# A graph attention layer on eight cores: adjacency tiles in pairs of 1 MB, constants as columns, and a new order around the maxima and the tail

## The chip, the cores and the metric

The kernel runs on the 8 cores of one Trainium2 chip. Each core computes 1024 of the 8192 rows of the output; the cores exchange nothing. The time is that of the slowest core, in microseconds of the device.

## The reference

x is [8192, 128] float32, adj is [8192, 8192] int32 with zeros and ones, W is [128, 128], and a1, a2, gamma and beta have 128 entries.

```
Wh = x @ W.T;  si = Wh @ a1;  sj = Wh @ a2
e = leaky_relu(si[:, None] + sj[None, :], 0.2)
alpha = softmax(where(adj == 0, -1e9, e), axis=1)      # 0 where a row has no neighbour
agg = alpha @ Wh
out = layer_norm(x + elu(agg)) * gamma + beta          # over the 128 features, eps 1e-5
```

## The kernel before

**What is computed.** The leaky sum makes the softmax weight of a pair a maximum of two products of a row's and a column's factor. So the kernel forms, for 128 columns j at a time (a tile), the weight block wgt = min(max(p(i), g(j)), adj bits) in one VectorE instruction of 128 x 1024 (L575), and TensorE multiplies it with the column's features, scaled by a factor q(j), plus q(j) itself as 129th column (L287). The sums, 8 blocks of 128 rows x 129 columns, stay in PSUM (acc) over all 64 tiles. A float32 product is recorded as two passes, so a tile has 16 of them. W is applied after the aggregation, to the normalised sums.

**Stages.** The factors are taken relative to the greatest column score known so far. There are three stages (tiles 0 to 15, 16 to 39, 40 to 63); at the start of the second and the third the maximum over more columns is formed, p is made anew in the other of p_one and p_two, and ScalarE rescales acc. A maximum takes part_max on VectorE (L537, all scores known), column_max on TensorE (L293, spreads the 128 partial maxima to every partition), whole_max on VectorE (L545), then gaps and rises (L550, L558), leaky and drops, and exponentials on ScalarE. MAX_AT = {10: 1, 34: 2} says when: part_max ahead of tile 11 and 35, column_max on TensorE ahead of its tile 12 and 36 (L363), whole_max on VectorE ahead of tile 13 and 37.

**Head.** VectorE scores the rows' own 8 blocks (own_score, L517, in two halves) and column groups of 4 blocks (score, L529). TensorE spreads the own scores over all partitions (spread, L282, two halves) and ScalarE copies them (L472); then come the first maximum and the first exponentials. In between TensorE runs products of zeros (warm, L275), which only keep it busy, and clears acc (L269).

**Loads.** SyncE issues every DMA, in the order of loads_of(): 16 loads of x (4 blocks, 258 KB), the adjacency tiles, 512 KB each, into a ring of 20 buffers, and, behind tile 40, load_tail: the projection matrix and gamma and beta, each broadcast to 128 partitions. A load into a used buffer waits until VectorE is done with its tile. The last 12 tiles are loaded in two parts, 640 columns first ("b"), then 384 ("c"), so that blocks 0 to 4 of the output can end before blocks 5 to 7. VectorE may be up to 12 tiles (SLOTS) ahead of TensorE. X_AT says ahead of which tiles further groups of x are loaded and scored.

**Tail.** The output's blocks are taken in four parts, (0,1,2), (3,4), (5,6) and (7). For each: ScalarE copies the sums out of PSUM (take_sums, L444), VectorE inverts the denominators (invert), TensorE transposes (turn, L331), ScalarE copies (take_turned, L451), TensorE projects (L343), ScalarE forms exponential and positive part (L459, L465), VectorE adds, takes statistics, centres and scales (L610 to L654), GpSimd raises the variance to -1/2 (L719), and SyncE stores. The order of all of it is written out by hand, once for each engine:

```
for b in range(4):            # TensorE, after the wide end tiles
    end_block(b)
turn(0); end_block(4); project(0)
# end tiles of blocks 5 to 7, with turn(1) behind the second, project(1) behind the fourth
end_block(5); end_block(6); end_block(7); turn(2); turn(3); project(2); project(3)

take_turned(1); take_sums(2); exponential(1); positive(1); take_sums(3)   # ScalarE, middle
```

An engine does its list in order, so take_sums(2), which waits for block 6, holds exponential(1).

Of the kernel before, what the change touches and what calls it, by code (L numbers as in the profile page):

```python
# [7 lines left out]
I32 = mybir.dt.int32  # L8
# [31 lines left out]
FIRST_GROUPS = STAGES[0][1] // XB  # L40
X_AT = {0: 4, 2: 5, 4: 6, 6: 7, 8: 8, 10: 9, 14: 10, 18: 11, 22: 12, 26: 13, 30: 14, 34: 15}
MAX_AT = {10: 1, 34: 2}


def loads_of():

    order = [f"x{n}" for n in range(FIRST_GROUPS)] + ["a0"]
    for t in range(1, NT - ENDS):
        if t - 1 in X_AT:
            order.append(f"x{X_AT[t - 1]}")  # L50
        order.append(f"a{t}")
        if t == 40:
            order.append("tail")
    for c in range(len(SPANS)):
        order += [f"{'bc'[c]}{t}" for t in range(NT - ENDS, NT)]
    return order
# [14 lines left out]

def gat_kernel(nc, x_flat, adj_t, a_and_w, w_t, gamma, beta, out):

    ctx = ExitStack()
    with ctx:
# [18 lines left out]
        aw_sb = sb("aw_sb", [P, 2 + D])  # L94
        wt_sb = sb("wt_sb", [P, D])
        gamma_sb = sb("gamma_sb", [P, D])
        beta_sb = sb("beta_sb", [P, D])
        ident = sb("ident", [P, P])
# [24 lines left out]
        v1_row, v2_row = (work[:, n, :] for n in range(2))  # L123
        v_ps = p_two[:, 0:2 * D]

        def max_ps_of(s):
# [9 lines left out]
        tail_loaded = sem("tail_loaded")  # L136
        adj_loaded = [sem(f"adj_loaded{k}") for k in range(BUFS)]
        late_loaded = [sem(f'late_loaded{k}') for k in range(ENDS)]
# [68 lines left out]
        def end_sem(t, c):  # L207

            return adj_loaded[t % BUFS] if c == 0 else late_loaded[t - (NT - ENDS)]

# [7 lines left out]
        def _(sp):  # L218
# [6 lines left out]
            def load_adj(t):  # L225
                if t >= BUFS:

                    sp.wait_ge(e_ready, t - BUFS + 1)
                sp.dma_start(adj_sb[:, t % BUFS, :], adj_t[t, :, :]).then_inc(adj_loaded[t % BUFS], 16)

            def load_end(t, c):

                if c == 0:

                    sp.wait_ge(e_ready, t - BUFS + 1)
                sp.dma_start(adj_sb[:, t % BUFS, span(c)], adj_t[t, :, span(c)]).then_inc(end_sem(t, c), 16)

            def load_tail():
                sp.dma_start(wt_sb[:, :], w_t).then_inc(tail_loaded, 16)
                sp.dma_start(gamma_sb[:, :], gamma.partition_broadcast(P)).then_inc(tail_loaded, 16)  # L240
                sp.dma_start(beta_sb[:, :], beta.partition_broadcast(P)).then_inc(tail_loaded, 16)

# [23 lines left out]
        def _(pe):  # L266
# [23 lines left out]
            def column_max(s):  # L290
# [3 lines left out]
                                 start=True, stop=True).then_inc(max_done, 1)  # L294

            def tile(t):
                if t > 0:
                    pe.wait_ge(e_ready, t + 1)
                pe.wait_ge(scaled, t + 1)
                for b in range(OWN):  # L300
                    if t == 0 and b % (OWN // 2) == 0:

                        pe.wait_ge(half_ready, b // (OWN // 2) + 1)
                    if t == STAGES[stage_of(t)][0] > 0:

                        pe.wait_ge(rescaled, (stage_of(t) - 1) * OWN + PARTS[part_of(b)][1])
                    mm = product(t, b)
                    if t + 1 == STAGES[stage_of(t)][1] and b + 1 == PARTS[part_of(b)][1] < OWN:
                        mm.then_inc(part_used, 1)
                mm.then_inc(used, 1)  # L310

            def end_block(b):
                for t in range(NT - BY_BLOCK, NT):
                    mm = product(t, b)
                mm.then_inc(block_done, 1)

# [17 lines left out]
            def project(k):  # L334
                b0, b1 = PARTS[k]

                pe.wait_ge(num_t_ready, k + 1)
                pe.wait_ge(tail_loaded, 16 * 3)
                if k in (1, 3):
# [14 lines left out]
            warm(4)  # L354
            spread(0)
            warm(2)
            spread(1)
            warm(2)
            column_max(0)
            warm(10)  # L360
            clear()
            for t in range(NT - ENDS):
                if t - 2 in MAX_AT:  # L363
                    column_max(MAX_AT[t - 2])
                tile(t)
# [4 lines left out]
            pe.wait_ge(end_ready, ENDS)  # L370
            for b in range(4):
                end_block(b)
            turn(0)
            end_block(4)
            project(0)
            for t in range(NT - ENDS, NT - BY_BLOCK):
                end_tile(t, 1)
                if t == NT - ENDS + 1:
                    turn(1)
                if t == NT - ENDS + 3:  # L380
                    project(1)
            pe.wait_ge(end_ready, 2 * ENDS)
            end_block(5)
            end_block(6)
            end_block(7)
            turn(2)
            turn(3)
            project(2)
# [3 lines left out]
        def _(act):  # L392
# [87 lines left out]
            for t in range(1, STAGES[0][1]):  # L480
                scale_tile(t)
            for s in (1, 2):
                t0, t1 = STAGES[s]
                factors(s)
                p_half(s, 0)
                p_half(s, 1)
                join(s)
                for t in range(t0, t0 + AHEAD):
                    scale_tile(t)
                rescale(s)  # L490
                for t in range(t0 + AHEAD, t1):
                    scale_tile(t)
# [6 lines left out]
            take_turned(1)  # L499
            take_sums(2)  # L500
            exponential(1)
            positive(1)
            take_sums(3)
            take_turned(2)
# [6 lines left out]
        def _(dve):  # L511
# [68 lines left out]
            def tile(t):  # L580
# [4 lines left out]
                if t == STAGES[s][0] > 0:  # L585
                    dve.wait_ge(g_ready, s + 1)
                    dve.wait_ge(p_ready, 2 * (s + 1))
                dve.wait_ge(adj_loaded[t % BUFS], 16 * (t // BUFS + 1))
                weights(t, slice(0, ROWS)).then_inc(e_ready, 1)

            def end_tile(t, c):

                dve.wait_ge(used, t - SLOTS + 1)
                dve.wait_ge(end_sem(t, c), 16 * (t // BUFS + 1) if c == 0 else 16)
                weights(t, span(c)).then_inc(end_ready, 1)
# [101 lines left out]

            dve.wait_ge(tail_loaded, 16 * 3)
            invert(0)
            for k in range(len(PARTS)):  # L700
                add_exponential(k)
                if k > 0:
                    scale(k - 1)
                add_positive(k)
                statistics(k)
                moments(k)
                variance(k)
                if k + 1 < len(PARTS):
                    invert(k + 1)
                centre(k)  # L710
# [22 lines left out]
def build_program(nc):  # L733
# [4 lines left out]
    x_flat = given("x_flat", [NT * P * DB])  # L738
    adj_t = given("adj_t", [NT, P, ROWS], I32)
    a_and_w = given("a_and_w", [D, 2 + D])  # L740
    w_t = given("w_t", [D, D])
    gamma, beta = (given(name, [D]) for name in ("gamma", "beta"))
    out = nc.dram_tensor("out", [ROWS, D], F32, kind="ExternalOutput").ap()
    gat_kernel(nc, x_flat, adj_t, a_and_w, w_t, gamma, beta, out)

# [31 lines left out]
```

## Time and profile before

| what | value |
|---|---|
| median of 3 runs | 158.3 us (157.29 to 158.3) |
| the profiled execution | 158.32 us |
| its longest span, core 7 | 156.5 us |
| spans of the eight cores | 149.3 to 156.5 us |
| busy on core 7: TensorE, VectorE, ScalarE | 134.2, 114.2, 38.6 us |
| moved by DMA on core 7 | 38.76 MB, mean 248 GB/s |

The profile is one execution, taken on every core; where no core is named, a view is of core 7, the slowest. Times are microseconds from the core's first instruction. DVE is VectorE, ACT ScalarE, PE TensorE's products, SP SyncE, which only issues DMAs. A busy TensorE is not one at its peak, as its instructions overlap. An arrow names what an engine waited for: "wgt <- adj_sb" with DMA is VectorE waiting for an adjacency tile. The slices are 40 equal parts of the span, 3.9 us each; a digit is tenths, 9 is 90% or more.

### The profile page before, as it was taken

How to read it: one execution, taken by the hardware profiler on the slowest of the kernel's cores; microseconds unless marked ns; L12 is line 12 of the kernel's file. 1: busy time of each engine (PE TensorE's matmuls, PEld its weight loads, DVE VectorE, ACT ScalarE, POOL GpSimd, SP SyncE). 2: the span in 40 equal slices, each digit the busy share in tenths (PEclk: the TensorE clock that was granted, in tenths of full speed). 3: DMA queues.
4: the chain of work that ended last, by engine and by line, in shares of the span. 5: the costliest groups of instructions: out<-in, count | busy, mean ns of one | idle time of the engine just before them, and what ended most of it. 6: DMA issues, size and time to landing. Idle time of an engine off the chain costs nothing.

```text
span 156.5 us, 2929 instructions; the slowest of 8 cores (149.3 to 156.5 us)
## 1 busy us (share of the span) xinstructions
PE 134.2 (86%) x1103; PEld 127.9 (82%) x1103; DVE 114.2 (73%) x296; ACT 38.6 (25%) x126; POOL 4.0 (3%) x12
## 2 busy tenths in 40 slices
PE   5829899999989999999999996999999179999500
PEld 2615799999979999999999986999999179999400
DVE  0585899994999887968875918796687598061893
ACT  3015920000259900000000689100000000341520
POOL 2000000000000000000000000000000000011111
PEclk9995999999999999999999999999999956999955
DMA  6799999999999999999995499999999970000111
GB/s 99 214 303 327 311 327 315 326 341 330 351 312 302 316 320 352 342 314 320 327 338 162 109 308 324 372 309 197 286 316 310 270 282 33 0 0 4 50 34 50
DMA packets 14926, 38.76 MB, mean 248 GB/s; under 512 B 1600, under 2 KB 4672, under 8 KB 14912
## 3 DMA queue, kind: packets, MB, share of 16 engines
q1 hardware_dynamic: 14912, 38.58, 78.3%
q8 instruction: 9, 0.15, 0.3%
q14 instruction: 5, 0.04, 0.1%
HBM read 38.04 MB, written 0.52 MB: 246 GB/s over the span
## 4 chain that ended last, share of the span: by engine, by line
PE 52%; DMA 21%; DVE 16%; issue 5%; ACT 2%; POOL 1%; SPq 1%; POOLq 0%; DVEq 0%; ACTq 0%
PE acc L287 47%; DMA adj_sb<-adj_t 21%; DVE wgt L575 6%; DVE junk L529 3%; PE acc L275 2%; DVE agg L558 1%; DVE junk L517 1%; DVE work L654 1%; ACT work L459 1%; PE p_one L282 1%; PE p_two L343 1%; ACT p_one L396 1%; DVE stats L627 1%; DVE top L545 1%; PE p_two L351 1%
## 5 line engine op out<-in xcount | busy, mean ns | idle before, releaser
L287 PE MATMUL acc<-x_sb,wgt 128*128 128x129 f32 x896 | 105.9, 280 | 6.9 <-DVE wgt L575 6.7
L287 PEld LDWEIGHTS acc<-x_sb,wgt 128*128 128x128 f32 x896 | 103.9, 196 | 8.2 <-DVE wgt L575 7.8
L575 DVE SCALAR_TENSOR_TENSOR wgt<-p_one,g_cols,adj_sb 128x1024 f32<-128x1024 f32 (+3 forms) x53 | 52.4, 1020 | 11.9 <-DMA adj_sb<-adj_t 11.0
L575 DVE SCALAR_TENSOR_TENSOR wgt<-p_two,g_cols,adj_sb 128x1024 f32<-128x1024 f32 x24 | 30.3, 1281 | 5.1 <-DMA adj_sb<-adj_t 5.0
L437 ACT ACTIVATE x_sb<-x_sb,q_cols 128x128 f32<-128x128 f32 x56 | 16.9, 414 | 0.1
L287 PE MATMUL acc<-own_scaled,wgt 128*128 128x129 f32 x128 | 14.7, 276 | 0.6 <-DVE wgt L575 0.6
L287 PEld LDWEIGHTS acc<-own_scaled,wgt 128*128 128x128 f32 x128 | 14.5, 192 | 0.8 <-DVE wgt L575 0.8
L529 DVE CUSTOM_DVE_ANT_0 junk<-x_sb,work 128x128 f32<-128x128 f32 x64 | 14.6, 289 | 0.3 <-DVE wgt L575 0.3
L403 ACT ACTIVATE g_cols<-gap 128x24 f32<-128x24 f32 (+1 forms) x3 | 0.6, 215 | 49.3 <-DVE gap L550 49.3
L444 ACT COPY sums<-acc 128x258 f32<-128x258 f32 (+2 forms) x4 | 1.5, 375 | 41.0 <-PE acc L287 41.0
L275 PE MATMUL acc<-zeros 128*128 128x387 bf16 x25 | 7.9, 474 | 1.9 <-POOL zeros L727 1.9
L610 DVE SCALAR_TENSOR_TENSOR work<-work,x_sb 128x256 f32<-128x256 f32 (+2 forms) x4 | 1.7, 426 | 7.7 <-ACT work L459 7.7
L275 PEld LDWEIGHTS acc<-zeros 128*128 128x128 bf16 x25 | 3.4, 138 | 4.6 <-issue 2.6
L719 POOL TENSOR_TENSOR rstd<-var_eps,minus_half 128x2 f32<-128x2 f32 (+2 forms) x4 | 2.9, 716 | 149.4 <-DVE var_eps L638 149.4
L517 DVE CUSTOM_DVE_ANT_0 junk<-x_sb,work 128x128 f32<-128x128 f32 x8 | 1.8, 287 | 5.7 <-ACT work L469 5.7
L529 DVE DVE_READ_ACCUMULATOR2_ANT s_cols<- 128x1 f32 x64 | 5.5, 85 | 0.0
L282 PEld LDWEIGHTS p_one<-ident,si_cols 128*128 128x128 f32 x16 | 1.9, 189 | 4.3 <-DVE si_cols L517 4.3
L282 PE MATMUL p_one<-ident,si_cols 128*128 128x128 f32 x16 | 2.3, 288 | 3.5 <-DVE si_cols L517 3.5
L431 ACT ACTIVATE acc<-acc,shrink 128x129 f32<-128x129 f32 x16 | 4.3, 358 | 1.3 <-PE acc L287 1.3
L545 DVE TENSOR_REDUCE top<-p_two 128x1 f32<-128x128 f32 x2 | 0.6, 291 | 4.2 <-PE p_two L293 4.2
L396 ACT ACTIVATE p_one<-agg 128x512 f32<-128x512 f32 x4 | 2.4, 597 | 3.3 <-DVE agg L558 3.3
L558 DVE TENSOR_SCALAR agg<-si_sb,top 128x512 f32<-128x512 f32 x6 | 2.9, 482 | 0.0
(54 smaller groups left out, 44.7 us busy)
## 6 DMA issues: line engine op xcount, KB each, us to landing
adj_sb<-adj_t SPq DMA_DIRECT2D x52, 512.0 KB, 17.7
x_sb<-x_flat SPq DMA_DIRECT2D x16, 258.0 KB, 15.1
adj_sb<-adj_t SPq DMA_DIRECT2D x12, 320.0 KB, 17.4
adj_sb<-adj_t SPq DMA_DIRECT2D x12, 192.0 KB, 11.7
out<-work SPq DMA_DIRECT2D x2, 128.0 KB, 1.8
out<-work SPq DMA_DIRECT2D x1, 192.0 KB, 2.1
aw_sb<-a_and_w SPq DMA_DIRECT2D x1, 65.0 KB, 2.2
wt_sb<-w_t SPq DMA_DIRECT2D x1, 64.0 KB, 14.4
```

The lines of the kernel that those rows point to most:

```text
L275: nc.tensor.matmul(acc[:, n % BANKS, 0:3 * DB], zeros[:, 0:P], zeros[:, :], start=True, stop=True, skip_group_check=True)
L282: mm = nc.tensor.matmul(p_one[:, b * P:(b + 1) * P], si_cols[:, b:b + 1].broadcast_to([P, P]), ident[:, :], start=True, stop=True)
L287: return nc.tensor.matmul(acc_of(b), wgt[:, t % SLOTS, b * P:(b + 1) * P], table_of(t), start=False, stop=t == NT - 1, skip_group_check=True)
L396: nc.scalar.activation((p_one, p_two)[s % 2][:, halves(h)], rise[:, halves(h)], ACT.Exp, scale=SLOPE - 1.0).then_inc(p_ready, 1)
L431: nc.scalar.activation(acc_of(b), acc_of(b), ACT.Copy, scale=shrink[:, s, b:b + 1]).then_inc(rescaled, 1)
L437: nc.scalar.activation(table_of(t)[:, 0:D], x_sb[:, t, 0:D], ACT.Copy, scale=q_cols[:, t:t + 1]).then_inc(scaled, 1)
L517: ins = nc.vector.tensor_tensor_reduce(junk[:, 2 + h, k, :], x_sb[:, b, 0:D], v1_row, 1.0, 0.0, ALU.mult, ALU.add, si_cols[:, b:b + 1])
L529: ins = nc.vector.tensor_tensor_reduce(junk[:, n % 2, k, :], x_sb[:, t, 0:D], v2_row, 1.0, 0.0, ALU.mult, ALU.add, s_cols[:, t:t + 1])
L545: nc.vector.reduce_max(top_of(s), max_ps_of(s), AX_X).then_inc(top_ready, 1)
L558: nc.vector.tensor_scalar(rise[:, halves(h)], si_sb[:, halves(h)], top_of(s), 0.0, ALU.add, ALU.max).then_inc(rise_ready, 1)
L575: return nc.vector.scalar_tensor_tensor(out=wgt[:, t % SLOTS, part], in0=(p_one, p_two)[s % 2][:, part], scalar=g_cols[:, t:t + 1], in1=ad ...
L719: nc.gpsimd.tensor_tensor(rstd[:, b0:b1], var_eps[:, b0:b1], minus_half[:, b0:b1], ALU.pow).then_inc(rstd_ready, 1)
```

## The change

Five things change.

1. Tiles 0 to 51 are laid out in pairs in HBM, [32, 128, 2, 1024], so that a partition's row of a pair is 8 KB in one piece. One DMA of 1 MB loads a pair, and waits for both its buffers. The last 12 tiles are loaded as before, in two parts each, out of rows that now lie 8 KB apart.
2. The projection matrix, gamma and beta are one array [128, 130], gamma and beta as columns. One load brings it, behind the pair of tiles 4 and 5. TensorE spreads the two columns over all partitions (widen_rows, ahead of its tile 8), ScalarE copies them to SBUF ahead of the second stage's factors.
3. In the head, the first column_max stands ahead of the second spread, with other numbers of warming products around. The later two stand one tile earlier on TensorE.
4. The groups 4 to 8 of x are loaded and scored one tile later, so that their loads fit between pairs.
5. In the tail, TensorE's transposes and projections are put between the products of a block, ScalarE forms part 1's exponential and positive part ahead of part 2's sums, and VectorE inverts the next part's denominators ahead of a part's statistics.

```diff
-X_AT = {0: 4, 2: 5, 4: 6, 6: 7, 8: 8, 10: 9, 14: 10, 18: 11, 22: 12, 26: 13, 30: 14, 34: 15}
+X_AT = {1: 4, 3: 5, 5: 6, 7: 7, 9: 8, 10: 9, 14: 10, 18: 11, 22: 12, 26: 13, 30: 14, 34: 15}
...
-    for t in range(1, NT - ENDS):
-        if t - 1 in X_AT:
-            order.append(f"x{X_AT[t - 1]}")
+    for t in range(2, NT - ENDS, 2):
+        for before in (t - 1, t):
+            if before in X_AT:
+                order.append(f"x{X_AT[before]}")
         order.append(f"a{t}")
-        if t == 40:
+        if t == 4:
             order.append("tail")
...
             def load_adj(t):
                 if t >= BUFS:
-                    sp.wait_ge(e_ready, t - BUFS + 1)
-                sp.dma_start(adj_sb[:, t % BUFS, :], adj_t[t, :, :]).then_inc(adj_loaded[t % BUFS], 16)
+                    sp.wait_ge(e_ready, t + 1 - BUFS + 1)
+                sp.dma_start(adj_sb[:, t % BUFS:t % BUFS + 2, :].rearrange("p a r -> p (a r)"),
+                             adj_t[t // 2, :, :, :].rearrange("p a r -> p (a r)")).then_inc(
+                    adj_loaded[t % BUFS // 2], 16)
...
-                sp.dma_start(adj_sb[:, t % BUFS, span(c)], adj_t[t, :, span(c)]).then_inc(end_sem(t, c), 16)
+                sp.dma_start(adj_sb[:, t % BUFS, span(c)], adj_t[t // 2, :, t % 2, span(c)]).then_inc(end_sem(t, c), 16)
 
             def load_tail():
-                sp.dma_start(wt_sb[:, :], w_t).then_inc(tail_loaded, 16)
-                sp.dma_start(gamma_sb[:, :], gamma.partition_broadcast(P)).then_inc(tail_loaded, 16)
-                sp.dma_start(beta_sb[:, :], beta.partition_broadcast(P)).then_inc(tail_loaded, 16)
+                sp.dma_start(wgb_sb[:, :], w_t_and_rows).then_inc(tail_loaded, 16)
...
+            def widen_rows():
+                pe.wait_ge(tail_loaded, 16)
+                for n in range(2):
+                    mm = nc.tensor.matmul(wide_ps[:, n * D:(n + 1) * D],
+                                          wgb_sb[:, D + n:D + n + 1].broadcast_to([P, P]), ident[:, :],
+                                          start=True, stop=True)
+                mm.then_inc(rows_wide, 1)
...
             spread(0)
+            warm(6)
+            column_max(0)
             warm(2)
             spread(1)
-            warm(2)
-            column_max(0)
-            warm(10)
+            warm(5)
             clear()
             for t in range(NT - ENDS):
-                if t - 2 in MAX_AT:
-                    column_max(MAX_AT[t - 2])
+                if t - 1 in MAX_AT:
+                    column_max(MAX_AT[t - 1])
+                if t == 8:
+                    widen_rows()
                 tile(t)
...
-            for b in range(4):
+            for b in range(3):
                 end_block(b)
+            end_block(3, 0, 4)
             turn(0)
-            end_block(4)
+            end_block(3, 4, BY_BLOCK)
+            end_block(4, 0, 2)
             project(0)
+            end_block(4, 2, BY_BLOCK)
             for t in range(NT - ENDS, NT - BY_BLOCK):
                 end_tile(t, 1)
+                if t == NT - ENDS:
+                    turn(1)
                 if t == NT - ENDS + 1:
-                    turn(1)
-                if t == NT - ENDS + 3:
                     project(1)
             pe.wait_ge(end_ready, 2 * ENDS)
             end_block(5)
             end_block(6)
-            end_block(7)
+            end_block(7, 0, 4)
             turn(2)
+            end_block(7, 4, BY_BLOCK)
             turn(3)
...
+            act.wait_ge(rows_wide, 1)
+            nc.scalar.copy(wide_sb[:, :, :].rearrange("p n k -> p (n k)"), wide_ps).then_inc(rows_ready, 1)
+            act.wait_ge(rows_ready, 1)
             for s in (1, 2):
...
             take_turned(1)
-            take_sums(2)
             exponential(1)
             positive(1)
+            take_sums(2)
             take_sums(3)
...
-                dve.wait_ge(adj_loaded[t % BUFS], 16 * (t // BUFS + 1))
+                dve.wait_ge(adj_loaded[t % BUFS // 2], 16 * (t // BUFS + 1))
...
                 add_positive(k)
+                if k + 1 < len(PARTS):
+                    invert(k + 1)
                 statistics(k)
                 moments(k)
                 variance(k)
-                if k + 1 < len(PARTS):
-                    invert(k + 1)
                 centre(k)
...
-        adj_t = rows.reshape(ROWS, NT, P).transpose(1, 2, 0)
+        adj_t = rows.reshape(ROWS, NT // 2, 2, P).transpose(1, 3, 2, 0)
```

## Rows read from the trace of the kernel before

**Rows 1.** Spans of two cores, us from first to last instruction, and mean granted TensorE clock.

```profile
core 5: 149.7 us, clock 0.969
...
core 7: 156.5 us, clock 0.943
```

**Rows 2.** The page, part 2, core 7: granted clock, DMA share, rate by slices.

```profile
PEclk9995999999999999999999999999999956999955
DMA  6799999999999999999995499999999970000111
GB/s 99 214 303 327 311 327 315 326 341 330 351 312 302 316 320 352 342 314 320 327 338 162 109 308 324 372 309 197 286 316 310 270 282 33 0 0 4 50 34 50
```

**Rows 3.** Stretches of core 7: length, busy us by engine, PEclk, DMA share, GB/s last.

```profile
49.00:80.00 31.00, 31.00 (x280) 31.00 (x279) 25.97 (x59) 5.76 (x20) 0.00 (x0) 1.00 1.00 327
80.00:94.00 14.00, 13.54 (x116) 12.93 (x114) 7.89 (x13) 6.50 (x23) 0.00 (x0) 1.00 0.71 214
94.00:104.00 10.00, 8.71 (x78) 8.71 (x79) 8.30 (x7) 4.55 (x16) 0.00 (x0) 1.00 1.00 349
104.00:112.00 8.00, 8.00 (x74) 8.00 (x73) 5.69 (x5) 0.00 (x0) 0.00 (x0) 1.00 0.96 234
112.00:123.00 11.00, 9.91 (x89) 9.72 (x88) 8.60 (x10) 0.00 (x0) 0.00 (x0) 1.00 0.99 294
```

**Rows 4.** Stretches of core 5, the same columns.

```profile
49.00:80.00 31.00, 31.00 (x278) 31.00 (x279) 27.41 (x61) 6.90 (x25) 0.00 (x0) 1.00 0.98 329
80.00:94.00 14.00, 13.94 (x121) 13.53 (x121) 9.38 (x14) 5.36 (x19) 0.00 (x0) 1.00 0.91 288
```

**Rows 5.** Timeline of core 7, SyncE's DMA issues: start us, us, what, count.

```profile
70.49 1.05 SPq L239 DMA_DIRECT2D wt_sb<-w_t  x1
...
74.32 17.38 SPq L229 DMA_DIRECT2D adj_sb<-adj_t  x11
```

**Rows 6.** Timeline of core 7, VectorE, 78 to 98 us: start, us, what, [idle before].

```profile
84.01 0.29 DVE L545 TENSOR_REDUCE top<-p_one 128x1 f32<-128x128 f32 x1 [2.65 <-PE p_one L293]
...
89.40 1.28 DVE L575 SCALAR_TENSOR_TENSOR wgt<-p_one,g_cols,adj_sb 128x1024 f32<-128x1024 f32 x1
93.96 1.28 DVE L575 SCALAR_TENSOR_TENSOR wgt<-p_one,g_cols,adj_sb 128x1024 f32<-128x1024 f32 x1 [3.28 <-DMA adj_sb<-adj_t]
```

**Rows 7.** Chain of waits of core 7 in order of time: start us, us, what.

```profile
45.73 38.02 PE acc L287 x336
...
136.25 0.67 PE p_two L343 x6
...
140.26 4.04 PE acc L287 x36
...
144.59 0.64 ACT work L459 x2
...
148.11 0.64 ACT work L459 x2
```

**Rows 8.** Timeline of core 7, TensorE, before its end blocks.

```profile
126.23 8.35 PE L287 MATMUL acc<-x_sb,wgt 128*128 128x129 f32 x48 [4.31 <-DVE wgt L575]
```

**Rows 9.** Timeline of core 5, TensorE: tile 1, and before the end blocks.

```profile
20.32 12.77 PE L287 MATMUL acc<-own_scaled,wgt 128*128 128x129 f32 x112 [1.23 <-DVE wgt L575]
...
122.09 5.63 PE L287 MATMUL acc<-x_sb,wgt 128*128 128x129 f32 x48 [1.00 <-DVE wgt L575]
```

**Rows 10.** The page, part 5: busy, mean ns of one | idle before, releaser.

```profile
L529 DVE CUSTOM_DVE_ANT_0 junk<-x_sb,work 128x128 f32<-128x128 f32 x64 | 14.6, 289 | 0.3 <-DVE wgt L575 0.3
L403 ACT ACTIVATE g_cols<-gap 128x24 f32<-128x24 f32 (+1 forms) x3 | 0.6, 215 | 49.3 <-DVE gap L550 49.3
```

**Rows 11.** Timeline of core 7, ScalarE, from 12 to 15 us.

```profile
12.32 0.59 ACT L472 COPY si_sb<-p_one 128x512 f32<-128x512 f32 x1 [3.86 <-PE p_one L282]
...
13.94 0.60 ACT L396 ACTIVATE p_one<-agg 128x512 f32<-128x512 f32 x1 [1.04 <-DVE agg L558]
```

**Rows 12.** The page, part 6: count, KB each, median us to landing.

```profile
adj_sb<-adj_t SPq DMA_DIRECT2D x52, 512.0 KB, 17.7
```

More of the change, by code:

```diff
@@ L69, in part_of, with gat_kernel @@
     return next(k for k, (b0, b1) in enumerate(PARTS) if b < b1)
-def gat_kernel(nc, x_flat, adj_t, a_and_w, w_t, gamma, beta, out):
+def gat_kernel(nc, x_flat, adj_t, a_and_w, w_t_and_rows, out):
     ctx = ExitStack()
@@ L94, in gat_kernel @@
         aw_sb = sb("aw_sb", [P, 2 + D])
-        wt_sb = sb("wt_sb", [P, D])
-        gamma_sb = sb("gamma_sb", [P, D])
-        beta_sb = sb("beta_sb", [P, D])
+        wgb_sb = sb("wgb_sb", [P, D + 2])
+        wide_sb = sb("wide_sb", [P, 2, D])
         ident = sb("ident", [P, P])
@@ L124, in gat_kernel @@
         v_ps = p_two[:, 0:2 * D]
+        wide_ps = p_two[:, 0:2 * D]
+        wt_sb = wgb_sb[:, 0:D]
+        gamma_sb, beta_sb = (wide_sb[:, n, :] for n in range(2))
         def max_ps_of(s):
@@ L136, in gat_kernel @@
         tail_loaded = sem("tail_loaded")
-        adj_loaded = [sem(f"adj_loaded{k}") for k in range(BUFS)]
+        rows_wide = sem("rows_wide")
+        rows_ready = sem("rows_ready")
+        adj_loaded = [sem(f"adj_loaded{k}") for k in range(BUFS // 2)]
+        early_loaded = [sem(f'early_loaded{k}') for k in range(ENDS)]
         late_loaded = [sem(f'late_loaded{k}') for k in range(ENDS)]
@@ L207, in end_sem @@
         def end_sem(t, c):
[L209 removed]
+            return (early_loaded, late_loaded)[c][t - (NT - ENDS)]
         def halves(h):
@@ L310, in tile, with end_block @@
                 mm.then_inc(used, 1)
[L312 to L315, printed above, removed]
+            def end_block(b, n0=0, n1=BY_BLOCK):
+                for n in range(n0, n1):
+                    mm = product(NT - BY_BLOCK + n, b)
+                if n1 == BY_BLOCK:
+                    mm.then_inc(block_done, 1)
             def end_tile(t, c):
@@ L337, in project @@
                 pe.wait_ge(num_t_ready, k + 1)
-                pe.wait_ge(tail_loaded, 16 * 3)
+                pe.wait_ge(tail_loaded, 16)
                 if k in (1, 3):
@@ L696, in _ @@
                     end_tile(t, c)
-            dve.wait_ge(tail_loaded, 16 * 3)
+            dve.wait_ge(rows_ready, 1)
             invert(0)
@@ L738, in build_program @@
     x_flat = given("x_flat", [NT * P * DB])
-    adj_t = given("adj_t", [NT, P, ROWS], I32)
+    adj_t = given("adj_t", [NT // 2, P, 2, ROWS], I32)
     a_and_w = given("a_and_w", [D, 2 + D])
-    w_t = given("w_t", [D, D])
-    gamma, beta = (given(name, [D]) for name in ("gamma", "beta"))
+    w_t_and_rows = given("w_t_and_rows", [D, D + 2])
     out = nc.dram_tensor("out", [ROWS, D], F32, kind="ExternalOutput").ap()
-    gat_kernel(nc, x_flat, adj_t, a_and_w, w_t, gamma, beta, out)
+    gat_kernel(nc, x_flat, adj_t, a_and_w, w_t_and_rows, out)
 def kernel(x, adj, L0_gnn_W_w, L0_gnn_a1, L0_gnn_a2, L0_gnn_gamma, L0_gnn_beta):
@@ L757 @@
         "a_and_w": np.concatenate([np.stack([np.asarray(L0_gnn_a1), np.asarray(L0_gnn_a2)], axis=1), w], axis=1),
-        "w_t": np.ascontiguousarray(w.T),
-        "gamma": np.ascontiguousarray(L0_gnn_gamma),
-        "beta": np.ascontiguousarray(L0_gnn_beta),
+        "w_t_and_rows": np.concatenate(
+            [w.T, np.stack([np.asarray(L0_gnn_gamma), np.asarray(L0_gnn_beta)], axis=1)], axis=1),
     }
```

2 lines of the change are left out of this document (1 added, 1 removed).

## The prediction, made before the changed kernel was run

> **What bounds the kernel now.** I read the spans first. Core 7 takes 156.5 us and core 5 149.7 us [rows 1]; they run one program on equal amounts of data, so whatever parts them is a wait. Then the slices of core 7: its DMA share is 9 tenths or more from the 3rd to the 32nd with one break, the 22nd and 23rd, where the rate falls from 338 to 162 and 109 GB/s; ten slices on, in the 33rd and 34th, the granted TensorE clock falls to 5 and 6 tenths [rows 2], which is the lower of its levels, 1.2 GHz, for most of these slices instead of 2.4. Then stretches: from 49 to 80 us core 7 gets 327 GB/s at a DMA share of 1.00, from 80 to 94 us 214 GB/s at 0.71 [rows 3]. Core 5 gets 329 and then 288 [rows 4]. So both have the break, and core 7 the deeper one.
>
> What makes it? The loads that follow are issued on time: SP issues the three tail loads (the projection matrix, and gamma and beta broadcast to 128 partitions) from 70.49 us and the next adjacency loads from 74.32 us [rows 5], yet VectorE, done with tile 40 (the first on p_one, 89.40 us), waits until 93.96 us for tile 41 [rows 6]. A load issued at 74.3 us that lands at 93.9 us was queued, not late, and what stood in the queue ahead of it were the tail loads. The share below 1 says that the DMA engines sat in those packets without moving bytes. That is my reading; the rows show the coincidence, not the cause.
>
> What it costs is read at the end of the loop. TensorE takes 38.02 us for 336 passes, 16 a tile, 1.81 us each tile [rows 7], about the pace at which adjacency and features arrive, so lost stream time is not won back: core 7's TensorE idles 4.31 us before 126.23 us [rows 8] and goes on at the lower clock; core 5's idles 1.00 us before 122.09 us [rows 9]. From there to the end core 5 needs 149.7 - 122.09 = 27.6 us, core 7 30.3 us.
>
> The profiled execution took 158.32 us, 1.8 us more than its longest span, and stands at the median of the runs (158.3 us); the sum is made against it.
>
> **The change, part by part.**
>
> *Tail loads.* Three loads of 64 KB become one of 66.5 KB, plain rows, issued after the pair 4/5. Core 7 lost (327 - 214) x 14 / 327 = 4.8 us of stream between 80 and 94 us, core 5 (329 - 288) x 14 / 329 = 1.7 us. The old loads' own bytes (0.19 MB at 327 GB/s) are 0.6 us more, the new one's 0.2 us less. So the last wide end tile can be weighted 4.8 + 0.6 - 0.2 = 5.2 us earlier on core 7 and 2.1 us on core 5, if broadcasts are the cause (if not, 0.4 us). TensorE then goes on at 126.23 - 5.2 = 121.0 us, or 122.09 - 2.1 = 120.0 us. All cores now stream alike, so I take the mean, 120.5 us.
>
> *Rows widened on chip.* Two 128 x 128 products (four passes) on TensorE ahead of tile 8: six such passes took 0.67 us [rows 7], so 0.45 us, in the path of TensorE but not of DMA. Their wait is for a load issued among the first dozen and needed only at tile 8, seven tiles of 1.81 us after tile 1's 20.32 us [rows 9]. ACT's copy and its wait stand ahead of the second stage's factors; ACT idles 49.3 us in all for the gaps behind those factors [rows 10], and that covers the copy: 0 (without cover some 0.4 us).
>
> *First maximum ahead of the second spread.* The exponential at 13.94 us had ACT idle for 1.04 us on VectorE's rise, which waited for the maximum behind the second spread [rows 11]. With the maximum first, the rise is there when ACT's copy of that spread ends at 12.32 + 0.59 = 12.91 us: 1.0 us gained, less up to 0.3 us if the two warm-up products between hold the second spread back. Moving the score of group 4 from before tile 1 to before tile 2 takes 4 of 64 reductions, 14.6 / 16 = 0.9 us [rows 10], out of the 1.23 us that core 5's TensorE idles before tile 1 [rows 9]. Fewer warm-up products (15 for 14 in all, five instead of ten before the clearing) may leave the first tile at the lower clock; by then data, not TensorE, is short.
>
> *Later maxima one tile earlier.* VectorE idled 2.65 us before the reduction at 84.01 us [rows 6]; one TensorE tile (1.81 us) less. TensorE itself lost only some tenths there, and the new place waits for a part maximum that is a tile ahead: 0 taken, up to 0.7 us in reserve.
>
> *Pairs.* An even tile now lands with its odd neighbour, about 1.8 us later; an odd one as before. VectorE needs 1.28 us a tile [rows 6] and doubles up. The delay is paid once, not per pair, since arrivals keep their pace: 0 where TensorE is a tile behind VectorE, 1.8 us where it is not. I take it to eat the 1.0 + 0.9 us gained at the start on the path of the data, and to be covered on TensorE's. SP waits for two free buffers instead of one; a load lands 17.7 us after its issue [rows 12], ten tiles later, so the queue it waits in hides that; without it, it would be one tile. The rate is the open term. The trace has no 1 MB load: the nearest is 327 GB/s at a share of 1.00, the ends are 349 (core 7, 94 to 104 us) and 234 (104 to 112 us, where the 640-wide end tiles come in) [rows 3]. I take no change, since the engines are already never idle in the stretch that is nearest. The Trainium skill ("DMA: Bandwidth & Descriptors", Rules for kernel authors) asks for at least 1 MiB per DMA for full bandwidth; by it the pairs would be faster and the sum would be that of rival B. The same skill ("HBM Reference", Access) speaks against a large gain: two cores of a domain share its bandwidth and get about 358 GB/s each when both stream. The 327 and 349 GB/s of the rows lie under it and agree; by that page, as an estimate, at most a tenth is there to win.
>
> *Tail order.* Part 1's exponential stood on ACT behind the sums of part 2, so it began at 144.59 us, after the run of products that ends at 144.30 us, though its projection was done before 140.26 us [rows 7]. Moved ahead, part 1 is out of the way. Part 2's exponential waited until 148.11 us [rows 7] for a reciprocal queued behind part 1's statistics; with the reciprocal first it starts when its projection ends, about 147.1 us by the same pace (sums, two transposes of 0.11 us a pass, copy, four passes). The reciprocal of part 2 now makes VectorE wait until the sums are copied, some 0.4 us after 144.30, with part 1's statistics, moments and centring (about 2 us) queued behind; they are done by 146.8 us, before part 2's exponential, so that costs 0. Part 3's reciprocal puts two small instructions ahead of part 2's statistics. Of the 148.1 - 147.1 = 1.0 us I take 0.8 (0 to 1.2).
>
> **The sum.** Path of the data: 120.5 + 27.6 - 0.8 = 147.3 us. Path of TensorE on core 5: 149.7 - 1.0 (start) - 1.23 (tile 1) - 1.00 (end) - 0.8 (tail) + 0.45 (widening) = 146.1 us. The data end last. With the 1.8 us around the span: **149.1 us**, own range 147.3 to 151.
>
> **Rivals.**
>
> *B, larger loads stream faster.* At 349 instead of 327 GB/s the 27.3 MB of pairs take 78.1 instead of 83.4 us; the data are early and TensorE's path decides: 146.1 less what remains of stalls at the stage changes (up to 1 us), plus 1.8: 147.0 us (145.5 to 147.3). For: the 349. Against: a share of 1.00 at 327. Chance 0.17. The Trainium skill's rule on large transfers, named above, speaks for this rival.
>
> *C, the end tiles become the bound.* Their rows now lie 8 KB apart instead of 4 KB. The two stretches that they fill ran at 234 and 294 GB/s [rows 3]. The twelve wide ones are 3.93 MB, 14.9 us at their mean of 264; a fall by the same 264/327 again costs 3.5 us, TensorE idles and its clock falls, as on core 7 (30.3 against 27.6 us, 2.7 us): 147.3 + 3.5 + 2.7 + 1.8 = 155.3 us (151 to 156). Chance 0.12.
>
> *D, the break stays.* If it belongs to the stage change at tile 40 and not to the broadcasts, core 7 keeps its path but for the tail: 156.5 - 0.8 + 1.8 = 157.5 us. For: it lies at that stage change. Against: the stage change near 39 us has no such break (the 10th to 13th slices hold 302 to 351 GB/s [rows 2]), and the issues were in time. Chance 0.06.
>
> *E, slower: pairs stream worse.* If an 8 KB row per partition moves at less than 327 GB/s, every tile from 0 to 51 is late. With the 2.7 us of lower clock it decides where 27.3 MB take 8 us more, at about 298 GB/s; at 280 GB/s they take 14.1 us more: 147.3 + 14.1 + 2.7 + 1.8 = 165.9 us. For: 234 GB/s has been seen. Against: those rows were short, and these are long. Chance 0.05.
>
> **How the numbers follow.** Forecast 0.60, B 0.17, C 0.12, D 0.06, E 0.05. About 1% (1.6 us) is what a measurement of this kernel can tell from no change. Forecast, B and C are faster by more: 0.89; D is within: 0.06; E slower: 0.05. The range 145.5 to 153.5 us leaves out D, E and the upper half of C, 0.17 together.
>
> **What would show it.** The slices after: no break near tile 40, and TensorE's clock at 9 to the end, on all cores; spans within 2 us of each other. The wait of TensorE before the end blocks: about 1 us or none. The steady stretch at 327 GB/s (B: 340 or more; E: below 300). The end stretch near 260 GB/s (C: below 230). The first product near 15.5 us, the exponential of part 1 before the last block's products, part 2's about 2.9 us after block 6. I am wrong if the break is there without broadcasts, or if VectorE waits for pairs long enough that TensorE stops between tiles 12 and 40.

## The result, and the profile after

The changed kernel takes **149.7 us** (median of 4 runs, 149.24 to 150.38) against 158.05 us for the kernel before in the runs beside it (157.29 to 158.3, 4 runs): a ratio of 0.948, with a 95% interval of 0.943 to 0.954. The profiled execution took 149.24 us, its longest span is core 1's 147.7 us, so 1.5 us lie around the span. Some executions of any of these kernels run some per cent longer; every ratio, interval and single time below is of the others. Where no core is named, a view of the changed kernel is of core 1. L293 is now the line of the products, L600 that of the weights.

Spans and mean granted clock, as in [rows 1]:

```profile
core 1: 147.7 us, clock 0.976
...
core 5: 146.7 us, clock 0.985
core 6: 146.8 us, clock 0.975
core 7: 147.6 us, clock 0.981
```

The eight cores lie within 1.0 us of each other; before they lay 7.2 us apart. The slices of the page, as in [rows 2]:

```profile
PEclk9999999999999999999999999999999999999955
DMA  4899999999999999999999999999999982002011
GB/s 105 210 295 324 316 322 302 320 338 308 349 338 330 328 345 326 334 320 349 321 334 351 320 357 322 340 338 212 344 278 279 268 298 97 0 0 58 0 36 53
```

No slice near tile 40 falls any more (the 22nd and 23rd move 351 and 320 GB/s), and the clock stays at its higher level until the tail. Stretches, with the columns of [rows 3]:

```profile
49.00:80.00 31.00, 31.00 (x280) 31.00 (x280) 25.06 (x59) 6.18 (x22) 0.00 (x0) 1.00 0.99 334
80.00:94.00 14.00, 14.00 (x126) 13.86 (x125) 13.52 (x17) 6.55 (x24) 0.00 (x0) 1.00 1.00 338
94.00:104.00 10.00, 10.00 (x92) 10.00 (x92) 7.11 (x7) 4.51 (x16) 0.00 (x0) 1.00 0.95 284
104.00:112.00 8.00, 8.00 (x74) 8.00 (x73) 7.51 (x9) 0.00 (x0) 0.00 (x0) 1.00 0.99 307
112.00:123.00 11.00, 11.00 (x99) 10.92 (x98) 7.63 (x13) 0.00 (x0) 0.00 (x0) 1.00 0.92 276
```

The steady stretch runs at 334 GB/s (327 in [rows 3]), the one that held the break at 338 (214), and TensorE is busy without a gap from 49 to 123 us. Its timeline in the head and at the stage change, start us, us, what, [idle before]:

```profile
14.45 2.33 PE L293 MATMUL acc<-own_scaled,wgt 128*128 128x129 f32 x16 [0.71 <-DVE wgt L600]
17.05 13.30 PE L293 MATMUL acc<-own_scaled,wgt 128*128 128x129 f32 x112 [0.27 <-DVE wgt L600]
30.19 0.61 PE L306 MATMUL p_two<-ident,wgb_sb 128*128 128x128 f32 x4
...
35.98 2.05 PE L293 MATMUL acc<-x_sb,wgt 128*128 128x129 f32 x16 [1.22 <-DVE wgt L600]
...
46.16 14.11 PE L293 MATMUL acc<-x_sb,wgt 128*128 128x129 f32 x122 [0.50 <-DVE wgt L600]
```

And at the end, the same columns, first TensorE, then ScalarE:

```profile
128.49 0.83 PE L293 MATMUL acc<-x_sb,wgt 128*128 128x129 f32 x6
130.03 0.71 PE L359 MATMUL p_two<-wgb_sb,num_t 128*128 128x128 f32 x4 [0.71 <-ACT num_t L473]
130.58 6.42 PE L293 MATMUL acc<-x_sb,wgt 128*128 128x129 f32 x56
...
138.02 0.33 PE L347 MATMUL p_two<-ident,sums 128*128 128x128 f32 x1 [0.36 <-ACT sums L466]
```

```profile
128.06 0.89 ACT L481 ACTIVATE work<-p_two,rden 128x128 f32<-128x128 f32 x3
128.82 0.90 ACT L487 ACTIVATE agg<-p_two,rden 128x128 f32<-128x128 f32 x3
129.57 0.42 ACT L473 COPY num_t<-p_two 128x256 f32<-128x256 f32 x1
130.78 0.63 ACT L481 ACTIVATE work<-p_two,rden 128x128 f32<-128x128 f32 x2 [0.80 <-PE p_two L359]
...
136.15 0.37 ACT L466 COPY sums<-acc 128x258 f32<-128x258 f32 x1 [4.22 <-PE acc L293]
...
139.05 0.62 ACT L481 ACTIVATE work<-p_one,rden 128x128 f32<-128x128 f32 x2 [0.39 <-PE p_one L359]
```

A wait is new there: TensorE's projection of part 1 (130.03 us) waits 0.71 us for ScalarE's copy (129.57 us), which stands behind part 0's exponential and positive part. Before, the projection stood two end tiles later, and no such wait was there.

TensorE starts its end blocks at 119.79 us (between 118.84 and 119.79 on all cores). On seven cores it comes to them without a wait; on core 4 it waits 0.72 us. The last wide end tile is weighted only 0.1 to 1.5 us before that: at the end of the loop the data and TensorE arrive almost together.

### The profile page after: what moved, and what is told of

Read it like the earlier page. It is cut to its first block, busy times and chain, and to the rows that moved or that the text cites. A ratio compares the mean times of both kernels' runs of the same rounds, so it can differ in the third digit from the quotient of the medians.

```text
span 147.7 us, 2909 instructions; the slowest of 8 cores (146.7 to 147.7 us)
## 1 busy us (share of the span) xinstructions
PE 132.1 (89%) x1106; PEld 125.5 (85%) x1106; DVE 112.7 (76%) x296; ACT 38.9 (26%) x127; POOL 4.1 (3%) x12
## 4 chain that ended last, share of the span: by engine, by line
PE 61%; DMA 16%; SPq 11%; DVE 4%; issue 3%; ACT 2%; POOL 0%; POOLq 0%; DVEq 0%
PE acc L293 59%; DMA adj_sb<-adj_t 16%; SPq L235 7%; SPq L228 4%; ACT work L481 1%; PE p_two L359 1%; DVE wgt L600 1%; DVE junk L554 1%; DVE work L679 1%; ACT agg L487 1%; POOL rstd L744 0%; PE p_one L359 0%; PE p_two L347 0%; POOLq L76 0%; SPq L247 0%
## 5 line engine op out<-in xcount | busy, mean ns | idle before, releaser
L293 PE MATMUL acc<-x_sb,wgt 128*128 128x129 f32 x896 | 102.7, 276 | 1.8 <-DVE wgt L600 1.7
L293 PEld LDWEIGHTS acc<-x_sb,wgt 128*128 128x128 f32 x896 | 101.1, 192 | 3.0 <-DVE wgt L600 2.6
L600 DVE SCALAR_TENSOR_TENSOR wgt<-p_one,g_cols,adj_sb 128x1024 f32<-128x1024 f32 (+3 forms) x53 | 51.5, 1017 | 11.3 <-DMA adj_sb<-adj_t 10.5
L600 DVE SCALAR_TENSOR_TENSOR wgt<-p_two,g_cols,adj_sb 128x1024 f32<-128x1024 f32 x24 | 30.0, 1278 | 6.1 <-DMA adj_sb<-adj_t 6.0
L459 ACT ACTIVATE x_sb<-x_sb,q_cols 128x128 f32<-128x128 f32 x56 | 16.9, 415 | 0.1
L293 PE MATMUL acc<-own_scaled,wgt 128*128 128x129 f32 x128 | 15.6, 279 | 1.0 <-DVE wgt L600 1.0
L293 PEld LDWEIGHTS acc<-own_scaled,wgt 128*128 128x128 f32 x128 | 14.7, 192 | 2.1 <-DVE wgt L600 1.1
L554 DVE CUSTOM_DVE_ANT_0 junk<-x_sb,work 128x128 f32<-128x128 f32 x64 | 14.5, 285 | 0.0
L281 PE MATMUL acc<-zeros 128*128 128x387 bf16 x24 | 6.6, 419 | 1.9 <-POOL zeros L752 1.9
L281 PEld LDWEIGHTS acc<-zeros 128*128 128x128 bf16 x24 | 2.8, 119 | 3.7 <-POOL zeros L752 1.9
L679 DVE SCALAR_TENSOR_TENSOR work<-work,rstd,wide_sb 128x128 f32<-128x128 f32 x8 | 2.4, 346 | 0.6 <-POOL rstd L744 0.4
```

What stands on the lines that cost most here:

```text
L281: nc.tensor.matmul(acc[:, n % BANKS, 0:3 * DB], zeros[:, 0:P], zeros[:, :], start=True, stop=True, skip_group_check=True)
L293: return nc.tensor.matmul(acc_of(b), wgt[:, t % SLOTS, b * P:(b + 1) * P], table_of(t), start=False, stop=t == NT - 1, skip_group_check=True)
L459: nc.scalar.activation(table_of(t)[:, 0:D], x_sb[:, t, 0:D], ACT.Copy, scale=q_cols[:, t:t + 1]).then_inc(scaled, 1)
L554: ins = nc.vector.tensor_tensor_reduce(junk[:, n % 2, k, :], x_sb[:, t, 0:D], v2_row, 1.0, 0.0, ALU.mult, ALU.add, s_cols[:, t:t + 1])
L600: return nc.vector.scalar_tensor_tensor(out=wgt[:, t % SLOTS, part], in0=(p_one, p_two)[s % 2][:, part], scalar=g_cols[:, t:t + 1], in1=ad ...
L679: nc.vector.scalar_tensor_tensor(out=work[:, b, :], in0=work[:, b, :], scalar=rstd[:, b:b + 1], in1=beta_sb[:, :], op0=ALU.mult, op1=ALU.a ...
```

## The experiments

They ran on two chips, on both of which the kernel before took about 160 us, in three groups of four (the first group on one chip, the other two on the other); one of the runs is the changed kernel itself. So ratios to the kernel before are compared, or runs of one group, and the absolute times in the first group's expectations are to be read some 2 us higher. Diffs are against the changed kernel unless said otherwise.

**What made the break.** The first kernel undoes the second part of the change: three tail loads behind tile 40 as before, and nothing widened on the chip.

```
-        if t == 4:
+        if t == 40:
             order.append("tail")
-  sp.dma_start(wgb_sb[:, :], w_t_and_rows)...
+  sp.dma_start(wt_sb[:, :], w_t)...
+  sp.dma_start(gamma_sb[:, :], gamma.partition_broadcast(P))...
+  sp.dma_start(beta_sb[:, :], beta.partition_broadcast(P))...
```

> The changed kernel, but with the old three tail loads (matrix, gamma and beta broadcast from HBM) behind the pair 40/41 and no widening on chip. Theory, the broadcasts make the break: it is back near tile 40 (a stretch of the 80 to 94 us window well below 300 GB/s), data for the last wide end tile come 2 to 5 us later, TensorE waits again before the end blocks on some cores and the time is 151 to 156 us, against 149.7 us for the changed kernel. Rival, the break belonged to the stage change or to the old single loads: no break, 149.7 us within 0.7 us.

It took 156.34 and 158.27 us, ratio 0.984 (0.976 to 0.992): about two thirds of the gain are gone, at the upper end of what was expected. The second kernel has the same three loads at the same place into the same buffers, but gamma and beta are stored in HBM as 128 equal rows, so that no load reads a row twice (the diff is against the first kernel):

```
-  sp.dma_start(gamma_sb[:, :], gamma.partition_broadcast(P))...
+  sp.dma_start(gamma_sb[:, :], gamma)...      # gamma given as [128, 128]; beta alike
```

> As e1, but gamma and beta lie in HBM already widened to [128, 128], so the three loads have the same size, the same 512-byte rows, the same place behind the pair 40/41, and only the source differs: 128 rows instead of one row read 128 times. Theory, the single source row is what holds the DMA engines: no break, the rate of 80 to 94 us stays above 320 GB/s, 149.7 us within 0.7 us. Rival, short rows or three loads in a row hold them: the break and the time are those of e1.

It took 151.43 us (151.40 to 151.66), ratio 0.947 (0.944 to 0.951), about 6 us less than the first kernel. Stretches of core 7, columns as above; the first fence is of the kernel with broadcasts, the second of the one with plain rows:

```profile
80.00:94.00 14.00, 14.00 (x125) 13.85 (x125) 11.56 (x24) 6.08 (x22) 0.00 (x0) 1.00 0.80 243
94.00:104.00 10.00, 5.88 (x36) 5.68 (x35) 4.29 (x4) 4.96 (x18) 0.00 (x0) 0.70 0.99 288
```

```profile
80.00:94.00 14.00, 14.00 (x126) 13.86 (x125) 12.43 (x23) 6.43 (x23) 0.00 (x0) 1.00 1.00 325
94.00:104.00 10.00, 10.00 (x92) 10.00 (x91) 8.06 (x7) 4.63 (x16) 0.00 (x0) 1.00 1.01 299
```

With broadcasts the share falls to 0.80 and the rate to 243 GB/s, VectorE and then TensorE wait, and the granted clock of the next stretch is 0.70. VectorE's and TensorE's own rows in the kernel with broadcasts (core 7):

```profile
98.58 1.28 DVE L584 SCALAR_TENSOR_TENSOR wgt<-p_one,g_cols,adj_sb 128x1024 f32<-128x1024 f32 x1 [6.88 <-DMA adj_sb<-adj_t]
```

```profile
99.92 30.34 PE L291 MATMUL acc<-x_sb,wgt 128*128 128x129 f32 x248 [4.12 <-DVE wgt L584]
```

Number of loads, bytes, row lengths and place are the same in both kernels (11182 DMA packets in each), so what is left is that, in each of two loads, one 512-byte row of HBM is read 128 times. By what mechanism that holds up the stream is not shown. The break does not hit the cores alike: cores 2 and 4 ended at 147.4 and 147.2 us, core 7 at 154.6. There is a pattern: of each pair of neighbours (0 and 1, 2 and 3, 4 and 5, 6 and 7) one core is hit and one largely spared. From 80 to 94 us cores 1, 3, 5 and 7 moved 212 to 243 GB/s here and the even ones 310 to 349; in the kernel before it was cores 1, 2, 4 and 7 with 214 to 226 and the others with 287 to 296. Why one of each pair was not tried.

The third kernel is the kernel *before* with this part alone (its load behind tile 5):

> The kernel before with the second part of the change alone: one load of the matrix and the two columns behind tile 5, widened on TensorE ahead of its tile 8. Theory, this part carries nearly all of the gain: no break, spans of all cores within 2 us, 149.5 to 151.5 us. Rival, the pairs carry it: above 154 us.

151.49 us, ratio 0.947 (0.945 to 0.950), spans of 148.3 to 149.7 us. That is the changed kernel's own ratio (0.948). All that is measurable of the gain is this part; on top of it the other four net to nothing that these intervals can tell, which the next runs take apart. Only with the broadcasts left in are the four worth something, the 1.6% of the first kernel.

**Pairs, and rows with gaps.** Single loads everywhere, in the old layout (end tiles' rows 4 KB apart again):

```
-    for t in range(2, NT - ENDS, 2):
+    for t in range(1, NT - ENDS):
...
-        adj_t = rows.reshape(ROWS, NT // 2, 2, P).transpose(1, 3, 2, 0)
+        adj_t = rows.reshape(ROWS, NT, P).transpose(1, 2, 0)
```

> The changed kernel with tiles 0 to 51 laid out and loaded one by one, as before (the end tiles' rows 4 KB apart again); all else as changed. Theory, the rate of pairs is within 2% of that of single loads and their later even tiles starve TensorE around tiles 10 to 16: single loads are 0.3 to 1.2 us faster, 148.5 to 149.4 us, and TensorE's idle time before tile 16 is below 1 us. Rival, the pairs' rate (334 GB/s in 49 to 80 us, against 327 before) is needed: single loads are 1 to 2 us slower, 150.7 to 151.7 us, and the rate is back at 327.

152.36 us, ratio 0.954 (0.950 to 0.959). Tile 16 starts at 46.2 to 47.3 us, earlier than with pairs, but the rate from 49 to 80 us is 324 GB/s on core 1, and TensorE waits 0.4 to 2.1 us before its end blocks on every core. The time gained in the head was not there at the end, and single loads were not faster, as the theory had it. The repeat of the changed kernel, in the second group, is the measure for what follows:

> The changed kernel itself, beside the three that follow on one chip, so that they can be compared: a ratio of about 0.948 to the kernel before, as in its first timing; both theories expect that.

151.57 us, ratio 0.949 (0.945 to 0.954). Against it, pairs are worth some 0.8 us over singles, which is not shown, as the two intervals overlap. Next, only tiles 0 to 15 were loaded singly, out of the pair layout:

```
+                if t < ALONE:                 # ALONE = 16
+                    sp.dma_start(adj_sb[:, t, :], adj_t[t // 2, :, t % 2, :])...
+                    return
```

> The changed kernel with tiles 0 to 15 loaded one by one (out of the same layout) and pairs from tile 16. Theory, pairs starve TensorE at the start and feed it better later: TensorE's idle time before tile 16 falls from about 2 us to 1 us or less, tile 16 starts 0.8 to 1.5 us earlier, and the time falls by 0.3 to 0.8 us until the last wide end tile's data bind. Rival, the data bind at the end anyway: TensorE waits there for what it gained, and the time stays within 0.2 us.

158.16 us, ratio 0.990 (0.986 to 0.993): 6.6 us slower than the repeat, which neither theory had. What differs from single loads in the old layout is that the 4 KB rows of a tile lie 8 KB apart. A third kernel gave these 16 tiles an array of their own, without gaps:

> The changed kernel with tiles 0 to 15 loaded singly, as before the change, from an array of their own in which each tile's rows stand one behind the other; pairs from tile 16 on. It repeats the run with tiles 0 to 15 loaded singly out of the pair layout, without the gaps. Theory (the gaps made that run slow, and pairs starve TensorE in the first tiles): 18 to 37 us go at 310 GB/s or more, tile 16's product about 1 us earlier than with pairs, and the time 0 to 0.8 us below the changed kernel. Rival (single loads are slow in themselves): 18 to 37 us again near 280 GB/s, and the time 4 to 7 us above the changed kernel.

151.54 us, ratio 0.946 (0.942 to 0.950). The stretch from 18 to 37 us on core 1, in this order: the changed kernel's repeat, single with gaps, single without gaps.

```profile
18.00:37.00 19.00, 16.84 (x147) 16.28 (x146) 15.07 (x48) 1.92 (x7) 0.00 (x0) 1.00 0.96 313
```

```profile
18.00:37.00 19.00, 16.93 (x142) 16.08 (x142) 14.82 (x49) 2.37 (x8) 0.00 (x0) 1.00 1.00 279
```

```profile
18.00:37.00 19.00, 19.00 (x170) 18.82 (x169) 16.96 (x55) 1.86 (x7) 0.00 (x0) 1.00 0.98 314
```

Gaps cost a tenth of the rate, 279 against 314 GB/s at a share of 0.98 to 1.00 (276 to 285 against 310 to 321 on the eight cores). Without them TensorE has no gap in this stretch and tile 16 starts 1.9 us earlier than in the repeat (mean of cores, 47.1 against 49.0 us). Yet the time is the same: TensorE then waits more often between 38 and 59 us, where VectorE waits 1.1 to 1.5 us at a time for adjacency (core 1), and on six cores 0.2 to 0.8 us before the end blocks; at tile 36 only 0.3 us of the 1.9 are left. A faster head only meets the data sooner.

The changed kernel itself has such gaps, in its end tiles. So these were laid out one behind the other:

```
-  sp.dma_start(adj_sb[:, t % BUFS, span(c)], adj_t[t // 2, :, t % 2, span(c)])...
+  sp.dma_start(adj_sb[:, t % BUFS, span(c)], (ends_b, ends_c)[c][t - (NT - ENDS), :, :])...
```

> The changed kernel with one difference: the wide and the narrow end tiles are laid out one behind the other in HBM, so that a load's rows have no gaps between them (in the changed kernel a row of 2.5 KB or 1.5 KB stands 8 KB from the next). Theory (gaps between rows cost rate, as when tiles 0 to 15 were loaded singly out of the pair layout and moved 278 GB/s in place of 315): the rates from 104 to 123 us rise from about 285 to 305 GB/s to 310 or more, the last wide tile's weights start about 1 us earlier, the waits of 0.4 to 1.7 us of TensorE ahead of the end blocks on some cores go, and the time falls by 0.2 to 0.8 us. Rival (the shorter rows, not the gaps, set the rate): the rates stay within 2% and the time within 0.2 us.

150.31 us, ratio 0.939 (0.935 to 0.942), a ratio 1.1% below the repeat's. Two stretches of core 1, of the repeat and then of this kernel:

```profile
94.00:104.00 10.00, 10.00 (x90) 10.00 (x91) 8.31 (x8) 6.88 (x25) 0.00 (x0) 1.00 0.97 292
104.00:112.00 8.00, 8.00 (x74) 8.00 (x73) 7.52 (x8) 0.00 (x0) 0.00 (x0) 1.00 1.01 302
```

```profile
94.00:104.00 10.00, 10.00 (x92) 10.00 (x91) 8.29 (x7) 4.59 (x16) 0.00 (x0) 1.00 1.00 329
104.00:112.00 8.00, 8.00 (x74) 8.00 (x73) 7.23 (x10) 0.00 (x0) 0.00 (x0) 1.00 1.00 319
```

The last wide tile is weighted 2.9 us earlier (mean of cores, 116.8 against 119.8 us), and the waits before the end blocks (0.4 to 1.7 us on three cores of the repeat) are gone from all. It gained more than the 0.2 to 0.8 us expected. The profiles show the end blocks 1.1 us earlier in the mean, but 0.7 of that is there at tile 36, before any end tile is needed. The cause of those 0.7 us was not found; it may be the scatter of single profiles.

**The tail.** The old tail order in the changed kernel (TensorE, ScalarE and VectorE):

> The changed kernel with the old order of the tail on TensorE, ScalarE and VectorE. Theory, the new order saves 0.9 us behind the last product and costs 1.1 us ahead of it (0.71 us of it a new wait of TensorE before part 1's projection): the old tail is as fast as the new, within 0.4 us. Rival, as predicted, the new order saves 0.8 us: the old tail is 0.8 us slower.

151.35 us, ratio 0.946 (0.942 to 0.950): no different from the repeat. On all cores of the two profiles the end blocks to the last product take 16.6 to 16.7 us with the old order and 17.8 to 17.9 with the new, the last product to the end 11.1 and 10.0. Then only the turn and projection of part 1 were put back behind the second and fourth end tiles:

```
-                if t == NT - ENDS:
-                    turn(1)
                 if t == NT - ENDS + 1:
+                    turn(1)
+                if t == NT - ENDS + 3:
                     project(1)
```

> The changed kernel with part 1's transpose and projection put back behind the second and the fourth end tile, as before; all else new. Theory, TensorE's wait of 0.71 us for ScalarE's copy goes and nothing takes its place, since part 1's exponential still has some 4 us before block 6 ends: 0.5 to 0.9 us faster than the changed kernel. Rival, the data of the last end tiles bind there or part 1 comes too late for VectorE: no gain.

150.12 us, ratio 0.940 (0.936 to 0.944), a ratio 1.0% below the repeat's; the medians are some 1.4 us apart, above the 0.5 to 0.9 expected. The projection on core 4 of the repeat has 0.71 us of idle before it; here it has none:

```profile
132.03 0.71 PE L359 MATMUL p_two<-wgb_sb,num_t 128*128 128x128 f32 x4 [0.71 <-ACT num_t L473]
```

```profile
131.41 0.61 PE L359 MATMUL p_two<-wgb_sb,num_t 128*128 128x128 f32 x4
```

From the start of the end blocks to the last product it now takes 16.8 to 16.9 us (cores 4 to 7) and the rest 10.0: both halves at or near their shorter value.

**Together.** The projection put back and the ends without gaps:

> The project step of part 1 behind the end tiles, and the end tiles laid out without gaps; pairs throughout. Theory: 1.0 to 1.5 us from the project step and 0.2 to 0.8 from the ends, so 1.2 to 2.3 us below the changed kernel, a ratio to the kernel before of 0.934 to 0.942. Rival (the ends give nothing): 0.94, as with the project step alone.

**149.37 us** (149.12 to 149.76), ratio 0.932 (0.928 to 0.936), 1.4% (medians) to 1.8% (ratios) below the changed kernel's repeat, and the best of all. With the first 16 tiles also loaded singly without gaps:

> Three things together: the project step of part 1 behind the end tiles as in the earlier run, the end tiles laid out without gaps, and tiles 0 to 15 loaded singly without gaps. Theory (the gains add): 1.0 to 1.5 us from the project step, 0.2 to 0.8 from the ends, 0 to 0.8 from the first tiles, so 1.2 to 3 us below the changed kernel, a ratio to the kernel before of 0.93 to 0.942. Rival (data bind once the project step waits no more): no gain over the project step alone, 0.94.

150.13 us, ratio 0.938 (0.933 to 0.942): not better; single loads in the head add nothing here either.

## Why the prediction came out, step by step

The time was 149.7 us where 149.1 was said, but two steps missed by about a microsecond each in opposite directions, and cancelled; that the total came so close is in part luck. The cause of the gain was named rightly.

- **Tail loads (5.2 us on core 7).** Right in cause: the pair of runs with and without a row read 128 times settles what the trace of before could only suggest. In size, this part alone took 8.5 us off the kernel before (159.97 to 151.49 us), where the prediction had 5.2 us of stream and 2.7 us of lower clock behind it on core 7; in the changed kernel about 6 us come with the broadcasts. One reading was wrong: a DMA share below 1 does not say that the engines sat in the packets of these loads, as the share counts the time in packets. On core 7 of the kernel with broadcasts the share is 0.36 from 86 to 88 us, at 90 GB/s, and the 384 packets of 512 bytes of the three loads took 20.4 us together, 1.3 us for each of 16 engines. For the rest of that time they had no packet under way; what they waited for is not shown.
- **Which path ends last.** Wrong. The data were to let TensorE go on at 120.5 us, with TensorE's own path 1.2 us shorter. TensorE came to the end blocks at 118.8 to 119.8 us, on seven cores without waiting. The prediction's figure for TensorE's path on core 5, 146.1 us less the tail of 26.8, is 119.3 us; core 5 measured 118.84. The last wide tile was weighted by 118.0 to 119.7 us, so the data were 0.8 to 2.5 us earlier than said, 1.5 in the mean. The rate can account for 1.1 us of that: 45 us from 49 to 94 us at 335 instead of 327 GB/s. So on seven of the eight cores it was TensorE's path that decided, if by little: the order that rival B had, without the rate that B asked for.
- **Pairs at an unchanged rate.** Missed by little: 334 and 338 GB/s against 327, and 330 and 335 against 324 and 324 in the runs with pairs and with singles. The Trainium skill ("DMA: Bandwidth & Descriptors", Rules for kernel authors), which asks for at least 1 MiB per DMA for full bandwidth, has the direction; its worth here, where the queue never ran dry, is 2 to 3%. Rival B needed 349 GB/s, which did not come. The 358 GB/s a core that the prediction cites stand in the Trainium skill ("HBM Reference", Specifications (TRN2)).
- **Head.** The first product came at 14.45 us, 1.0 us before the 15.5 said, and tile 1's wait fell from 1.23 to 0.27 us, the 0.9 us that were argued; the sum for TensorE's path had taken off all of the 1.23. That pairs eat this gain was also said, but on the path of the data, with TensorE covered. TensorE was not: it idled 0.6 to 1.5 us in all between 26 and 36 us, waiting for tiles that come in twos (1.22 us at 35.98 us on core 1; with tiles 0 to 15 loaded singly without gaps it is 0 to 0.3 us). Of 2.3 us gained at the first product (mean of cores, 14.5 against 16.8 us) 0.7 is left at tile 16 (47.8 against 48.4, before rounding 47.76 and 48.44).
- **Widening.** Four passes took 0.61 us (30.19 us in TensorE's timeline) where 0.45 was said.
- **Later maxima.** 0 said, with up to 0.7 us in reserve, and a gain of 0.5 us came: VectorE waits 0.38 us for the maximum instead of the 2.65 us of [rows 6], and tiles 36 to 40 take 7.3 instead of 7.8 us of TensorE's time on every core measured.
- **Tail order (-0.8 us).** Wrong as a net. What was argued came: part 1's exponential begins before the last block's products, part 2's 2.9 us after block 6, and the last product to the end takes 10.0 instead of 10.9 us. But TensorE's list was not followed with ScalarE's beside it. The projection of part 1, two end tiles earlier, found ScalarE busy with part 0 (from 128.06 to 129.57 us) and waited 0.71 us; the end blocks to the last product take 17.9 instead of 16.7 us, 1.2 us more. The term of -0.8 us was thus about +0.3: 0.9 us won behind the last product, 1.2 lost ahead of it. The two runs on the tail show it: old order the same, one step put back 1.0% faster, with the end blocks at 16.8 to 16.9 us. So some 1.0 us of the 1.2 goes with that one step, more than its wait of 0.71 us; where the rest of it lies was not traced.
- **Rival C.** Not the outcome, but its mechanism exists: rows with gaps ran at 279 instead of 314 GB/s in the head, and at 292 and 302 instead of 329 and 319 at the end. Its price was put at 6 us; taking the gaps out of the end tiles was worth about 1, as these are only 6.3 of 38 MB. What C named, 8 KB apart instead of 4, was not tried by itself; with single loads and rows 4 KB apart the stretch from 104 to 112 us ran at 300 to 311 GB/s on the eight cores, with the changed kernel's repeat at 276 to 302.
- **The sum.** 119.8 + 27.9 = 147.7 us on core 1 where 120.5 + 26.8 = 147.3 stood, and 1.5 us around it for 1.8.

One of the marks named for a wrong prediction came close: TensorE did stop for VectorE, shortly, but at tiles 6 to 10 and not between 12 and 40 (its wait of 0.4 to 0.9 us before tile 15 is there in the kernel before too, 0.7 us), and it cost most of the head's gain.

## What to carry to other kernels

When a stream of loads breaks, look at what stands in the queue ahead of the first late one, and at the address pattern of its source, not at its bytes: here two loads of 64 KB, each reading one row 128 times, cost about 6 us, and stored as plain rows they cost nothing measurable. When an engine's step is moved earlier, read the timeline of each engine that feeds it at the new time; a gain at one end of the tail was paid back by a wait at the other. Two paths that end within a microsecond of each other hide each other's gains: single improvements of the head were worth nothing here, the two on the end of the loop and the tail added up.

## What the runs showed that was not expected

One 512-byte row of HBM read by 128 partitions, twice over, takes the rate of core 7's whole stream from 325 to 243 GB/s over 14 us (share 0.80), while core 4 of the same execution kept 349; in both profiles with such loads it is one core of each pair of neighbours that loses most. Rows of 4 KB lying 8 KB apart load at 279 GB/s and the same rows without gaps at 314, at a share of 0.98 to 1.00 both times, so the share does not tell the two apart; only the rate does.
